# Criss-cross attention: x added in half-size pieces, and the diagonal's mask set by one wide matmul per bank

**Profiler page.** The page is one execution under the profiler, slowest core; times in us unless marked ns, Lnnn a source line. Parts: engine busy times, 40 slices in busy tenths (PEclk is TensorE's granted clock), DMA queues, the critical chain, the costliest instruction groups (busy, mean ns, idle before and its releaser), DMA issues.

```text
span 3550.0 us, 72109 instructions
## 1 busy us (share of the span) xinstructions
PE 2886.0 (81%) x25884; PEld 1887.9 (53%) x25884; DVE 2043.7 (58%) x3124; ACT 1265.6 (36%) x3056; POOL 1869.0 (53%) x1844
## 2 busy tenths in 40 slices
PE   0699996967799997777689999586779999776666
PEld 0344444867544444677644444585744444466555
DVE  8676678642576678833367666863245555772222
ACT  0233335723133333743223333562413333372222
POOL 0598894000399997100169998400039999704444
PEclk9999998999899998999899999799989999898888
DMA  9799981499978886799978877799988999689999
GB/s 376 279 315 306 318 295 54 157 404 376 355 264 267 280 280 160 166 328 386 385 270 278 285 259 238 142 259 376 372 318 271 268 280 279 163 183 353 383 382 365
DMA packets 529067, 1018.33 MB, mean 287 GB/s; under 512 B 29088, under 2 KB 292256, under 8 KB 516000
## 3 DMA queue, kind: packets, MB, share of 16 engines
q1 hardware_dynamic: 277552, 579.92, 45.0%
q10 hardware_dynamic: 237552, 335.85, 25.5%
q0 software_dynamic: 13824, 100.67, 14.8%
HBM read 678.71 MB, written 438.30 MB: 315 GB/s over the span
## 4 chain that ended last, share of the span: by engine, by line
PE 62%; DMA 18%; DVE 8%; ACT 3%; issue 3%; SPq 2%; POOL 1%; ACTq 0%; POOLq 0%; DVEq 0%
PE banks L593 56%; DMA feed_tiles<-v_rows_scratch 13%; DMA region_w<-v_rows_scratch 2%; DVE region_c L1094 2%; SPq L450 2%; PE banks L618 2%; DVE region_b L1077 2%; DMA out_dram<-region_c 1%; DVE region_a L1158 1%; ACT region_c L870 1%; ACT region_a L868 1%; ACT region_c L884 1%; PE banks L680 1%; PE banks L681 1%; DVE region_c L1082 1%
## 5 line engine op out<-in xcount | busy, mean ns | idle before, releaser
L593 PE MATMUL banks<-region_w,region_b 128*128 128x512 f16 x6144 | 1411.1, 380 | 25.8 <-issue 25.8
L593 PEld LDWEIGHTS banks<-region_w,region_b 128*128 128x128 f16 x6144 | 596.9, 98 | 740.1 <-issue 61.7
L1175 DVE SCALAR_TENSOR_TENSOR region_c<-banks,region_c 128x512 f32<-128x512 f32 x512 | 345.2, 690 | 703.1 <-PE banks L593 364.8
L489 POOL TENSOR_SCALAR region_b<-region_b,vectors 128x512 f16<-128x512 f32 x240 | 181.6, 768 | 1009.5 <-DMA region_b<-x_dram 857.8
L818 ACT ACTIVATE region_b<-banks 128x512 f16<-128x512 f32 x512 | 306.5, 599 | 815.1 <-PE banks L593 813.0
L1048 DVE SCALAR_TENSOR_TENSOR region_b<-banks,region_b 128x512 f16<-128x512 f32 x512 | 352.4, 689 | 412.7 <-ACT region_b L818 408.7
L593 PE MATMUL banks<-region_b,region_w 128*128 128x128 f16 (+1 forms) x3840 | 501.0, 288 | 40.6 <-ACT region_c L884 22.2
L593 PE MATMUL banks<-region_a,feed_tiles 128*128 128x128 f16 x4512 | 306.6, 230 | 193.8 <-DMA feed_tiles<-v_rows_scratch 185.9
L593 PEld LDWEIGHTS banks<-region_b,region_w 128*128 128x128 f16 x3840 | 288.7, 100 | 228.1 <-ACT region_c L884 23.4
L593 PEld LDWEIGHTS banks<-region_a,feed_tiles 128*128 128x128 f16 x4512 | 278.5, 104 | 219.7 <-DMA feed_tiles<-v_rows_scratch 153.4
L884 ACT ACTIVATE region_c<-banks,vectors 128x512 f32<-128x512 f32 x512 | 341.5, 689 | 135.7 <-PE banks L593 86.7
(11 more groups left out here) (124 smaller groups left out, 3972.1 us busy)
## 6 DMA issues: line engine op xcount, KB each, us to landing
region_b<-x_dram SPq DMA_DIRECT2D x156, 1024.0 KB, 11.3
feed_tiles<-v_rows_scratch SPq DMA_DIRECT2D x268, 512.0 KB, 7.4
v_rows_scratch<-region_b ACTq DMA_DIRECT2D x128, 1024.0 KB, 6.7
out_dram<-region_c ACTq DMA_DIRECT2D x256, 512.0 KB, 8.7
out_dram<-x_dram POOLq DMA_DIRECT2D x96, 1024.0 KB, 11.4
feed_tiles<-x_dram SPq DMA_DIRECT2D x64, 1024.0 KB, 11.4
v_scratch<-region_b ACTq DMA_DIRECT2D x64, 1024.0 KB, 9.0
region_w<-v_rows_scratch SPq DMA_DIRECT2D x116, 512.0 KB, 7.2
```

The source lines that it names most:

```text
L489: nc.gpsimd.tensor_scalar(x_high[s][:, k], wide[:, k], norm_scale[:, k:k + 1], norm_bias[:, k:k + 1], ALU.mult, ALU.add).then_inc(pool_cha ...
L593: last = pe.matmul(dst, left[a](k), right[c](k), start=(at == 0), stop=(at == len(passes) - 1))
L1175: nc.vector.scalar_tensor_tensor(out=part, in0=bank4[:, s].rearrange("p (r n) -> p r n", r=R), scalar=ATT_DOWN, in1=part, op0=ALU.mult, op ...
```

**Old kernel.**

- median of three runs: 3553.35 us
- the profiled execution: 3551.52 us, span 3550.0 us
- TensorE matmuls: 2886.0 us busy, 81%
- VectorE: 2043.7 us, 58%
- GpSimd: 1869.0 us, 53%
- ScalarE: 1265.6 us, 36%
- the 96 additions to `out_dram`, L503: 1024 KB each, 11.4 us from issue to landing
- moved by DMA: 1018.33 MB, mean 287 GB/s

**Reference program.**

```python
x = x + criss_cross(_gn(x))          # x: (4, 512, 128, 128) f32
# with q = Wq x + bq, k = Wk x + bk, v = Wv x + bv
e_row = jnp.einsum('bchw,bchi->bihw', q, k)
e_col = jnp.einsum('bchw,bcjw->bjhw', q, k)
e_col = jnp.where(diag, -jnp.inf, e_col)
attn = jax.nn.softmax(jnp.concatenate([e_row, e_col], axis=1), axis=1)
a_row, a_col = attn[:, :w], attn[:, w:]
out = jnp.einsum('bihw,bchi->bchw', a_row, v) + jnp.einsum('bjhw,bcjw->bchw', a_col, v)
```

**Patch.** The pieces of x become 1024 columns instead of 2048, so there are 192 transfers of 512 KB where there were 96 of 1024 KB. From the second pair of a projection on, one piece of chunk 0 follows the pair's first group and one of chunk 1 its second; the pieces that would fall to the first pair are added after those of chunk 2. In the column scores' turns a piece follows every second turn instead of every fourth. Behind `stack_in` come all 16 small pieces of chunk 3, where there were seven large ones. In the stage of column scores one matmul of 512 columns opens each bank with the mask, and the two matmuls of each column add to it.

```diff
--- before.py
+++ after.py
@@ -289,7 +289,7 @@
         x_chunk = x.rearrange("b (k p) h w -> b k p h w", p=P)
         out_chunk = out.rearrange("b (k p) h w -> b k p h w", p=P)
         x_rows, out_rows = (a.rearrange("b (k p) h w -> b k p (h w)", p=P) for a in (x, out))
-        PIECE = 2048
+        PIECE = 1024
         PIECES = H * W // PIECE
 
         by_row = (q_pair, k_high, k_low)
@@ -503,23 +503,21 @@
                     pool.dma_start(out_rows[b - 1][k][:, cut], x_rows[b - 1][k][:, cut],
                                    accum_op=ALU.add).then_inc(residual_in[k], 16)
 
-                def pair(j, q, k):
+                def pair(j, q):
                     for s in range(NS):
                         group(j, q, s)
-                    if b > 0:
-                        residual(k, j * 2 + q - k * PIECES)
-
+                        if b > 0:
+                            residual(s, j * 2 + q)
+
+                assert NI == PIECES
                 group(0, 0, 1)
                 if b > 0:
                     for s in range(S):
                         pool.wait_ge(acc_out[s], STORED * b * KC + 16)
-                    residual(0, 0)
-                pair(0, 1, 0)
-                assert NI == 2 * PIECES
-                for k in range(2):
-                    with pool.Fori(max(k * NI // 4, 1), (k + 1) * NI // 4) as j:
-                        for q in range(2):
-                            pair(j, q, k)
+                pair(0, 1)
+                with pool.Fori(1, NI // 2) as j:
+                    for q in range(2):
+                        pair(j, q)
 
 
                 pool.wait_ge(qk_ready, (b + 1) * NG)
@@ -546,14 +544,15 @@
                         k_turn(k_low_cols[n], k_low_pairs, n).then_inc(k_turned, 1)
                     else:
                         high.then_inc(k_turned, 1)
-                    if b > 0 and n % 4 == 3:
-                        residual(2, n // 4)
+                    if b > 0 and n % 2 == 1:
+                        residual(2, n // 2)
                 if b > 0:
-                    for f in range(UNITS // 4, PIECES):
+                    for f in range(UNITS // 2, PIECES):
                         residual(2, f)
-                    residual(3, 0)
+                    residual(0, 0)
+                    residual(1, 0)
                     pool.wait_ge(stack_in[1], (b + 1) * 3 * 16)
-                    for f in range(1, PIECES):
+                    for f in range(PIECES):
                         residual(3, f)
 
                 def chunk(c):
@@ -653,9 +652,11 @@
                     for r in range(R):
                         q, kh, kl = column(u * R + r)
                         dst = bank4[:, s, r * P:(r + 1) * P]
-                        pe.matmul(dst, q, kh, start=True, stop=False)
-                        pe.matmul(dst, q, kl, start=False, stop=False)
-                        last = pe.matmul(dst, ident_b[:], far_b[:], start=False, stop=True)
+                        if r == 0:
+                            pe.matmul(bank4[:, s], ident_b[:], far_b[:].unsqueeze(1).broadcast_to([P, R, P]),
+                                      start=True, stop=False)
+                        pe.matmul(dst, q, kh, start=False, stop=False)
+                        last = pe.matmul(dst, q, kl, start=False, stop=(r == R - 1))
                     last.then_inc(score_done, 1)
 
 
```

**Outcome.** New time over old: 1.0118, so slower.

The changed kernel takes 3593.92 us (3580.12 to 3599.57, four runs) against 3549.84 us for the kernel before: a ratio of 1.0118, with a 95% interval from 1.0085 to 1.0151. It is 44 us slower; the forecast was 9 us faster. The profiled execution took 3580.12 us, the lowest of the four, so its trace holds 28.5 us of the loss (a span of 3578.5 us against 3550.0).

The account below looks back on a forecast made before the run. It took TensorE to bound the projection, VectorE and its turning copies the column scores, and the attention to wait for its feeds. From 3553 us, less 24 for shorter stalls, plus 15 for the moved MB: 3544 us, range 3522 to 3566.

Parts of the forecast that it names:

- The projection keeps its length: Projection: TensorE sets the pace, one issue per group fits behind each group, and the stage of 13.4 us per group stays.
- An issue among the turns is a break that lets VectorE's copy in, worth 24 us: Column scores: breaks about 4 us apart instead of 8 shorten two stalls by 5 and 3 us in three images.
- The cheaper mask buys almost nothing in the column scores: Column scores: TensorE waits 1.62 us before a bank, so the cheaper mask gains almost nothing there.
- The MB moved from the first pair to the end of the additions costs up to 5.5 us per image, 15 us: Attention's first loads: the moved 1 MB holds the transfer engines, up to 5.5 us in each of three images, about 15.
- The prediction's worst case, 3570 us: Column scores and attention: copies stall as before, while moved MB and doubled issues cost their full 5.5 us and some more.

**Why the prediction was wrong.**

The change made the kernel 1.18% slower (3593.92 against 3549.84 us), and the main cause is the denser additions among GpSimd's turning copies in the column scores: chunk 2 added in 0.5 MB pieces behind every second turn, with all else as before, took 3580.1 us against 3549.7, 30.4 of the 44 us. The prediction had this part as a gain of 24 us. In that kernel's trace the column scores of the three images with additions grew by 28.2 us, and VectorE's turning copies, 0.7 us when alone, took up to 14.1 us.

- **The projection keeps its length: right.** With an issue now behind every group, GpSimd still waits 0.3 us for TensorE, and the stage stayed at 417 to 420 us.

- **An issue among the turns is a break that lets VectorE's copy in, worth 24 us: this step failed, with its sign.** I had read that VectorE's stalled copies end about when GpSimd issues an addition, and took the issue for the gap. What ends a stall is a pause in GpSimd's copies. In the traces of the eight kernels (before, changed, and the six experiments) 65 of VectorE's turning copies took over 1.7 us, and 64 of them ended 0.55 or 0.56 us after a GpSimd copy behind which no other started for at least 1.1 us. In 11 of these stalls GpSimd issued additions in the midst, 14 in all, and VectorE went on waiting. In the kernel before, the pause ran from 1384.67 to 1387.60 us. The issue at 1384.43 us only stands at its start: 1.63 us of idle follow it, as GpSimd has to wait there for stores of v, and the first image, without additions, idles there for 1.17 us too. Where nothing holds GpSimd, its next copy starts 0.53 us into the issue, and from then on its copies overlap: by 0.3 us after one issue, 0.9 us after three without an idle gap between, against 0.05 us where no issue went before.

  This overlap goes with the stalls. Of the VectorE copies that began during a GpSimd copy, those where it overlapped the next one by 0.05 to 0.08 us took at most 1.6 us in 127 cases and 7.5 us in two; the 53 that began at an overlap of 0.09 us or more all took 2.97 us or more. VectorE's waiting does not make the overlap: in the changed kernel it stood at 0.3 us from the first issue on, 3 us ahead of VectorE's first copy. With all additions taken out from among the turns the overlap stays at 0.05 to 0.09 us, VectorE's copies take at most 1.6 us and the stage 58 us instead of 70. With GpSimd made to wait for VectorE before each issue, seven copies in a row took 3.2 to 5.0 us, each ending 0.56 us after the last of a block of GpSimd's copies. The issues alone do nothing: behind the last turn a VectorE copy that lay wholly within two of them took 0.75 us. So twice the issues, from the second turn on, put more of the turns into the overlapping state instead of breaking it up. The duration of the stall was in the rows; that an issue ended it was an inference from two events close in time, and the 0.54 us from an issue to the next copy, in the same timeline, spoke against it. How an issue makes the copies overlap, and how the overlap keeps VectorE out, no run here shows.

  The Trainium skill, on the page "SBUF — State Buffer" under "Who interferes with whom", says that a VectorE instruction in a two-port mode, which a copy can enter where its operands allow, contends with GpSimd for a shared pair of ports: the one that issues first gets the pair for its whole instruction, and the other "fully blocks". That GpSimd's copies keep VectorE's out agrees with the trace (14.1 us instead of 0.7); in which mode VectorE's copy ran, no run here shows. That the wait would be over with that one instruction does not agree, since a GpSimd copy lasts 1 to 2.5 us and VectorE waited through as many as twelve in a row, and the measurement decides.

- **The cheaper mask buys almost nothing in the column scores: half right.** TensorE still waits up to 1.7 us for a bank there. But the mask alone, in a kernel otherwise unchanged, cost 9.9 us (3559.65 against 3549.71 us, interval 6 to 15 us), and not in the column scores, which were no longer. Why is open.

- **The MB moved from the first pair to the end of the additions costs up to 5.5 us per image, 15 us: right in kind, its size too large.** (Three times 5.5 is 16.5; it had been taken as about 15.) Moved alone it cost 7.7 us (3560.9 against 3553.2, interval 4 to 15 us), 2.6 per image; the stage between column scores and attention held it. The price rises with the amount: the changed kernel with its 4 MB per image moved from among the turns to behind them was 18.4 us slower (3612.29 against 3593.92), although the column scores had become 59.7 us shorter in the three images of the trace, so some 78 us for 12 MB, 6.5 us per MB. This sum sets medians beside a stage of one trace, so it is an estimate.

- **The prediction's worst case, 3570 us, took the stalls to stay as they were.** That they could grow was not among the cases; the range ended at 3566 us, below even that case.

**What to carry to other kernels.**

Where two engines shut each other out, look for what really leaves a gap: read when the next instruction starts against the end of the one before, not what happens at about the same time. Here background transfers issued by GpSimd were not free between its own copies, even at 0.8 us each: VectorE's copies among them took up to 14 us. Nor could they simply be pushed back: with all of them issued behind the last turning copy, the column scores won some 60 us and the rest of the kernel lost some 78.

**What the runs showed of the hardware.**

- A GpSimd copy behind an issue starts 0.53 to 0.55 us after the issue does where nothing holds it (0.7 us in some places), and the overlap of GpSimd's recorded copies grows with each issue (0.05, 0.3, 0.6, 0.9 us) until GpSimd idles, while the copies keep starting every 0.98 us; 1.44 us of idle brought it down from 0.9 to 0.4 us.
- A VectorE copy that a run of GpSimd copies keeps out ends 0.55 or 0.56 us after the last of them, in 64 of 65 cases; the gaps of up to 0.42 us that an issue left in the run let none in.
- The overlap is not the whole story. In the first image, where nothing is issued among the turns and the overlap is 0.05 us, the first VectorE copy took 7.5 us in the profiles of two kernels and at most 1.6 us in those of the six others, and the column scores 64.2 us or about 59 us with it; the mask does not decide it, as the kernel before with only the first pair's MB moved took 59.1 us. And in the changed kernel the copy of 11.81 us, the one exception among the 65, got in at an overlap of 0.9 us, without an idle gap. What decides there is open.
- A transfer of 1 MB in two pieces held the transfer engines longer than in one: 100.7 MB took 16.4% of 3578.5 us (587 us) in 192 additions and 14.8% of 3550 us (525 us) in 96.
